# Attention kernel: value matmuls regrouped to 2, 2 and 4 tiles, and the work around them moved

**Trace summary.** How to read it: one execution, slowest core, us unless ns; L and a number is a source line. 1 busy time by engine, 2 the same in 40 slices (tenths; PEclk the granted TensorE clock), 3 DMA queues, 4 the chain that set the end, 5 groups by cost and what they waited for, 6 DMA issues and landing times.

```text
span 530.5 us, 6371 instructions
## 1 busy us (share of the span) xinstructions
PE 496.8 (94%) x2299; PEld 298.0 (56%) x2299; DVE 319.7 (60%) x593; ACT 251.0 (47%) x356; POOL 302.0 (57%) x166
## 2 busy tenths in 40 slices
PE   2999589889999999999999999999999999997997
PEld 2778457665554555554555545455555555543587
DVE  3926758575657575757566675757575656652323
ACT  2333884234545536463646465454646364635300
POOL 2601212128586858667775868586767767585800
PEclk9977699999999999999999999999999999996999
DMA  8000012434112011111111111111111111114305
GB/s 267 23 1 1 2 40 119 154 140 169 22 40 51 23 40 41 45 28 40 22 50 21 42 36 37 41 37 36 42 40 21 41 21 43 20 56 125 101 2 180
DMA packets 24005, 29.95 MB, mean 56 GB/s; under 512 B 10467, under 2 KB 17158, under 8 KB 23558
## 3 DMA queue, kind: packets, MB, share of 16 engines
q1 hardware_dynamic: 22822, 25.35, 16.9%
q0 software_dynamic: 1152, 4.19, 2.1%
HBM read 16.49 MB, written 8.65 MB: 47 GB/s over the span
## 4 chain that ended last, share of the span: by engine, by line
PE 62%; DVE 16%; ACT 13%; DMA 4%; issue 4%; SPq 1%; DVEq 0%
PE psO L1141 18%; DVE row_max L756 11%; PE psM L1021 10%; PE psS L1123 6%; PE psS L1111 5%; PE psM L1006 4%; ACT kk L575 3%; ACT kk L574 3%; PE psO L1154 3%; PE psS L1165 2%; PE psM L977 2%; ACT qq L573 2%; DVE psO L845 2%; PE psM L1165 2%; DVE k L747 2%
## 5 line engine op out<-in xcount | busy, mean ns | idle before, releaser
L456 POOL TENSOR_TENSOR acc<-acc,prob 128x1024 f32<-128x1024 f32 x96 | 228.7, 2383 | 68.3 <-ACT prob L617 63.2
L756 DVE TENSOR_REDUCE row_max<-psM 128x1 f32<-128x512 f32 x256 | 169.1, 688 | 53.9 <-PE psM L1021 50.0
L617 ACT ACTIVATE prob<-psS 128x1024 f32<-128x1024 f32 x128 | 130.9, 1024 | 121.5 <-PE psS L1123 121.1
L1141 PE MATMUL psO<-prob,v_raw 128*64 128x512 f32 x512 | 125.5, 612 | 0.0
L1021 PE MATMUL psM<-kk,qq 128*128 128x512 f32 x256 | 102.5, 433 | 5.7 <-DVE row_max L756 0.5
L1111 PE MATMUL psS<-qq,kk 128*128 128x512 f32 x256 | 84.1, 410 | 0.0
L1123 PE MATMUL psS<-qm,k 66*128 66x512 f32 x256 | 81.3, 399 | 0.0
L1021 PEld LDWEIGHTS psM<-kk,qq 128*128 128x128 f32 x256 | 44.8, 188 | 62.0 <-issue 30.4
L456 POOL TENSOR_TENSOR acc<-prob 128x1024 f32<-128x1024 f32 x16 | 37.8, 2362 | 47.6 <-ACT prob L617 47.6
L1141 PEld LDWEIGHTS psO<-prob,v_raw 128*64 128x64 f32 x512 | 31.4, 137 | 57.1 <-issue 47.5
L1111 PEld LDWEIGHTS psS<-qq,kk 128*128 128x128 f32 x256 | 46.2, 191 | 24.5 <-issue 14.6
(11 more groups left out here) (183 smaller groups left out, 551.7 us busy)
## 6 DMA issues: line engine op xcount, KB each, us to landing
qm<-qq SPq DMA_DIRECT2D x16, 256.0 KB, 2.9
v_d<-xnT POOLq DMA_DIRECT2D x8, 512.0 KB, 3.5
v_raw<-v_d SPq DMA_DIRECT2D x16, 256.0 KB, 2.9
wide<-weight_d SPq DMA_DIRECT2D x32, 128.0 KB, 2.8
x_sb<-in_x_dram SPq DMA_DIRECT2D x4, 512.0 KB, 6.7
base_d<-x_sb SPq DMA_DIRECT2D x1, 2048.0 KB, 8.5
wo_raw<-in_L_ffn_Wo_dram SPq DMA_DIRECT2D x2, 512.0 KB, 6.0
base<-base_d SPq DMA_DIRECT2D x1, 1024.0 KB, 9.7
```

What stands on the lines that cost most here:

```text
L456: nc.gpsimd.tensor_tensor(acc[:, u % 2, :], *ins, ALU.add).then_inc(sum_done, 1)
L617: act.activation(prob[:, s % NPB, :], psS[:, s % 2, :], ACT.Exp, scale=SCALE).then_inc(exp_done, 1)
L756: dve.reduce_max(row_max[:, m // NH, m % NH:m % NH + 1], unit_half(psM, m % NH), AX.X).then_inc(max_found, 1)
L1141: mm = pe.matmul(unit_half(psO, u % 2)[half * DH:(half + 1) * DH, :], v_raw[u % NS][:, t, :], unit_half(prob[:, (NT * u + t) % NPB, :], ha ...
```

**Starting point.**

| quantity | value |
|---|---|
| time of the profiled execution | 532.26 us |
| its span | 530.5 us |
| PE busy | 496.8 us (94%) |
| DVE busy | 319.7 us (60%) |
| POOL busy | 302.0 us (57%) |
| ACT busy | 251.0 us (47%) |
| mean granted clock | 0.965 |
| start of `turn_max` (line 1027) in three units | 227.55, 252.06, 276.57 us |
| TensorE busy from 252.06 to 276.57 us | 24.18 us of 24.51 |
| transfer of `neg_max` into `qm`: issue after the start of `turn_max` | 0.60 us |
| transfers into `qm`, issue to landing, median | 2.9 us |
| `turn_max` of the last unit starts | 472.64 us |
| the last four `pv_tile` end | 505.16 us |

**Task.**

```python
# B = 2, T = 1024, H = 8, DH = 64, TOPK = 3
s = sigmoid(x @ Ws); keep the three largest of each row's eight, the others are 0   # (b, t, h)
q, k, v = x @ Wq, x @ Wkv            # split into 8 heads of 64
attn = softmax(q * DH ** -0.5 @ k^T) # 1024 x 1024 for each batch and head
out  = attn @ v
proj = out @ Wo[h] + bo[h]           # per head, 256 columns
x    = x + sum over h of proj[h] * s[h]
```

**Change tried.** The four value tiles 4 to 7 of a unit, before issued as 4 and 5 behind tile 7 of the unit and 6 and 7 in the next unit, are all issued in the next unit behind its tile 1, with the denominators. The 16 `max_half` run in tiles 1 to 6, none in tile 0; `turn_max` and both halves of the projection stand behind the scores of tile 7. ScalarE keeps the maxima ahead of exponential 7 and does all the `keep_hi` behind it, with `keep_o_hi` of the previous unit ahead of them. There are six probability buffers for five. The output weights are fetched at the start of unit 14 and no longer at its end, and the last unit's sums are copied out of PSUM before they are scaled.

```diff
-    NPB = 5
+    NPB = 6
...
             for u in range(U):
+                if u == U - 2:
+                    sp.wait_ge(qk_done, NH * U)
+                    ... the two transfers into wo_raw, the one into base0 (from the end of the same iteration)
                 if u:
                     weigh(u - 1)
...
                 for t in range(NT):
-                    if t == 6 and u + 1 < U:
+                    if t == 7 and u + 1 < U:
                         keep_max(u + 1)
                     exp_tile(NT * u + t)
-                    if t >= 6 and u + 2 < U:
-                        keep_hi(u + 2, t - 6)
-                    if t == 0 and u >= 2:
-                        keep_o_hi(u - 2)
+                    if u == U - 1 and t < 4:
+                        split_wo_hi(t)
                     if t == 1 and u:
                         keep_den(u - 1)
-                    if u == U - 1 and t < 4:
-                        split_wo_hi(t)
-            keep_o_hi(U - 2)
+                    if t == 7:
+                        if u:
+                            keep_o_hi(u - 1)
+                        if u + 2 < U:
+                            for half in range(NH):
+                                keep_hi(u + 2, half)
+            act.wait_ge(pv_done, NT * U)
+            act.copy(o_last, unit_half(psO, (U - 1) % 2)).then_inc(last_kept, 1)
             keep_den(U - 1)
-            keep_o_hi(U - 1)
+            keep_o_hi(U - 1, o_last)
...
                 for m in range(NH * NT):
                     if more:
                         find_max(u + 1, m)
-                    if m == 3 and u >= 2:
-                        keep_o_lo(u - 2)
...
                 if more:
                     split_max(u + 1)
-                if u + 2 < U:
-                    for half in range(NH):
-                        keep_lo(u + 2, half)
                 if u:
                     scale_o(u - 1)
-            keep_o_lo(U - 2)
+                for half in range(NH):
+                    if u + 2 < U:
+                        keep_lo(u + 2, half)
+                    if half == 0 and u:
+                        keep_o_lo(u - 1)
...
             def max_half(v, m):
-                if m == 0:
-                    pe.wait_ge(kk_kept, NH * (v + 1))
+                if m < NH:
+                    pe.wait_ge(kk_kept, NH * v + m + 1)
+                    pe.wait_ge(q_lo_kept, NH * v + 1)
+                    pe.wait_ge(k_lo_kept, NH * v + m + 1)
+                if m == NT:
                     pe.wait_ge(q_lo_kept, NH * (v + 1))
-                    pe.wait_ge(k_lo_kept, NH * (v + 1))
...
-            GAPS = ((0, 0, 2), (0, 1, 1), (2, 0, 1), (0, 1, 2), (2, 0, 1), (0, 1, 2), (0, 0, 0), (0, 0, 0))
+            GAPS = ((0, 0, 0), (0, 0, 2), (2, 0, 1), (0, 1, 2), (2, 0, 1), (0, 1, 2), (2, 0, 0), (0, 0, 0))
...
                 for t in range(NT):
                     next_max(GAPS[t][0])
-                    if t == 6 and u + 1 < U:
-                        turn_max(u + 1)
                     score_pairs(u, t)
                     next_max(GAPS[t][1])
                     score_rest(u, t)
                     next_max(GAPS[t][2])
-                    if t >= 6 and u + 2 < U:
-                        if t == 6 and (u + 2) % B == 0:
+                    if t == 7 and u + 1 < U:
+                        turn_max(u + 1)
+                    if t == 7 and u + 2 < U:
+                        if (u + 2) % B == 0:
                             pe.wait_ge(wqk_split, 2 * ((u + 2) // B + 1))
-                        if t == 7:
-                            pe.wait_ge(max_kept, u + 2)
-                        project(u + 2, t - 6)
+                        project(u + 2, 0)
+                        pe.wait_ge(max_kept, u + 2)
+                        project(u + 2, 1)
...
                         if t == 1 and u:
-                            pv_tile(u - 1, NT - 2)
-                            pv_tile(u - 1, NT - 1)
+                            for late in range(NT // 2, NT):
+                                pv_tile(u - 1, late)
                             denominators(u - 1)
-                        if t > 1:
+                        if t in (3, 5):
                             pv_tile(u, t - 3)
                             pv_tile(u, t - 2)
-            pv_tile(U - 1, NT - 2)
-            pv_tile(U - 1, NT - 1)
+            for late in range(NT // 2, NT):
+                pv_tile(U - 1, late)
```

More of the change, by code:

```diff
@@ L136, in build @@
              ("wide", [P, HALF], F32)])
+        o_last = acc[:, 0, 0:HALF]
         base1 = wo_raw[:, :, :].rearrange("p h c -> p (h c)")[:, 0:NT * C].rearrange("p (t c) -> p t c", c=C)
@@ L264, in build @@
         o_done = sem("o_done")
+        last_kept = sem("last_kept")
         wo_landed = sem("wo_landed")
@@ L380, in _ @@
             for u in range(U):
+                if u == U - 2:
+                    sp.wait_ge(qk_done, NH * U)
+                    for part in range(2):
+                        sp.dma_start(wo_raw[part * DH:(part + 1) * DH, :, :], wo2.rearrange("h d c -> d h c")).then_inc(wo_landed, 16)
+                    sp.wait_ge(base_stored, 16)
+                    sp.dma_start(base0[:, :, :], base_d[:, 0:NT, :]).then_inc(base_fetched, 16)
                 if u:
@@ L392, in _ @@
                     copy_q(u + 2)
[L393 to L399, removed]
             sp.wait_ge(wo_hi_done, 4)
@@ L631, in keep_den, with keep_o_hi @@
                 act.copy(den_sb[:, :], unit_half(psO, 1 - w % 2)).then_inc(den_kept, 1)
-            def keep_o_hi(w):
+            def keep_o_hi(w, src=None):
                 h, b = divmod(w, B)
@@ L639, in keep_o_hi @@
                     act.wait_ge(base_stored, 16)
-                act.copy(o_hi[:, b, h, :], unit_half(psO, w % 2)).then_inc(o_hi_kept, 1)
+                act.copy(o_hi[:, b, h, :], unit_half(psO, w % 2) if src is None else src).then_inc(o_hi_kept, 1)
             for u in range(U):
                 for t in range(NT):
-                    if t == 6 and u + 1 < U:
+                    if t == 7 and u + 1 < U:
                         keep_max(u + 1)
                     exp_tile(NT * u + t)
-                    if t >= 6 and u + 2 < U:
-                        keep_hi(u + 2, t - 6)
-                    if t == 0 and u >= 2:
-                        keep_o_hi(u - 2)
+                    if u == U - 1 and t < 4:
+                        split_wo_hi(t)
                     if t == 1 and u:
                         keep_den(u - 1)
-                    if u == U - 1 and t < 4:
-                        split_wo_hi(t)
-            keep_o_hi(U - 2)
+                    if t == 7:
[6 more added lines that the diff above has]
+            act.copy(o_last, unit_half(psO, (U - 1) % 2)).then_inc(last_kept, 1)
             keep_den(U - 1)
-            keep_o_hi(U - 1)
+            keep_o_hi(U - 1, o_last)
         @block.vector
@@ L839, in weigh, with scale_o, keep_o_lo @@
                 dve.tensor_tensor(weight[:, :], rden[:, :], gate[:, :], ALU.mult).then_inc(weight_done, 1)
-            def scale_o(w):
+            def scale_o(w, sums=None):
                 dve.wait_ge(wide_fetched, 32 * (w + 1))
-                sums = unit_half(psO, w % 2)
+                sums = unit_half(psO, w % 2) if sums is None else sums
                 dve.tensor_tensor(sums, sums, wide[:, :], ALU.mult).then_inc(o_scaled, 1)
-            def keep_o_lo(w):
+            def keep_o_lo(w, src=None):
                 h, b = divmod(w, B)
                 dve.wait_ge(o_hi_kept, w + 1)
-                dve.tensor_tensor(o_lo[:, b, h, :], unit_half(psO, w % 2), o_hi[:, b, h, :], ALU.subtract).then_inc(o_done, 1)
+                dve.tensor_tensor(o_lo[:, b, h, :], unit_half(psO, w % 2) if src is None else src, o_hi[:, b, h, :], ALU.subtract).then_inc(o_done, 1)
             for u in range(U):
@@ L857, in _ @@
                         find_max(u + 1, m)
-                    if m == 3 and u >= 2:
-                        keep_o_lo(u - 2)
+                    if not more and m in (0, 3, 12, 15):
+                        split_wo((0, 3, 12, 15).index(m))
                     if m == 9 and u:
                         weigh(u - 1)
-                    if not more and m % 3 == 0 and m < 12:
-                        split_wo(m // 3)
                 if more:
                     split_max(u + 1)
-                if u + 2 < U:
-                    for half in range(NH):
-                        keep_lo(u + 2, half)
                 if u:
                     scale_o(u - 1)
-            keep_o_lo(U - 2)
+                for half in range(NH):
[3 more added lines that the diff above has]
+                        keep_o_lo(u - 1)
             def finish_pair(k):
@@ L885, in _ @@
             finish_pair(3)
-            scale_o(U - 1)
-            keep_o_lo(U - 1)
+            dve.wait_ge(last_kept, 1)
+            scale_o(U - 1, o_last)
+            keep_o_lo(U - 1, o_last)
             for k in range(4, NT):
@@ L1218, in _ @@
```

(11 more changed lines are left out.)

**Estimate beforehand.** TensorE was taken as nearly full in the 16 units, with a new wait for the copies behind the turn. Sum: 533.9 + 23.5 - 6.7 = 550.7 us; predicted 550 us, range 540 to 557 us.

**Outcome.** The edit cost 3.3% of the run time.

The kernel is slower: 556.86 us median over 11 runs (547.41 to 561.74) for 532.55 us (528.29 to 534.91, 10 runs). The ratio is 1.0326, 95% interval 1.0261 to 1.0392; it leaves out, on both sides, the runs more than 1.5% above the fastest of their kernel, so it is lower than the ratio of the medians. The profiled execution took 550.21 us with a span of 548.5 us, 18.0 us more than the 530.5 us of before.

What follows compares the result with a forecast made beforehand.

Steps and rivals of the forecast that it cites:

- The main cause: Behind the turn in each of 14 units: TensorE waits 1.7 us at max half 1 for ScalarE's and VectorE's copies.
- The unit was forecast at 26.0 us: One unit, turn to turn: 26.0 us, 1.5 more than before, adding 21 us over 14 units.
- the turn's wait for its last reduction: End of each unit: the turn of the maxima waits some 0.3 us for the last reduction.
- the two middle blocks: Middle of the unit: form unchanged, two blocks of 5.66 us each with max halves, score tiles and value tiles.
- The first unit: Start of the kernel: the first turn comes later, adding 2.5 us.
- The last unit and the end: Last unit: net 6.7 us shorter, from early output weights against a wait for the maxima; closing projection stays.
- one slow value group: Last unit: the half-clock stretch goes, in which eight value matmuls took 3.68 us and not 1.94.
- The early weights: Last unit: output weights land early, so its 3.92 us wait and the half-clock stretch go.
- the wait for the maxima's transfer: Last unit: its first scores wait about 2.5 us for the transfer of the maxima.
- a step that the prediction called unchanged: Very end of the kernel: the closing projection is bound by TensorE and stays.
- The saved switch: Each unit: one of four switches between value matmuls and the others goes, saving some 0.2 us.

**Why the prediction was right, and where its steps missed.**

**The main cause was named.** The prediction said that the copies behind the turn of the maxima (six on ScalarE, and VectorE's pieces behind them), with both projection halves in a row and no value matmuls behind them, would end later than TensorE reaches max half 1 (the second matmul for the maxima of the unit after), by 1.7 us in each of 14 units. The trace has a wait of 1.51 us of the matmuls in a unit (1.92 us of the weight load), 20.7 us in total, and it ends with VectorE's last piece of k. With value tiles 4 and 5 alone put back behind tile 7, and all else of the change kept, the kernel takes 516.9 us, beside 529.7 us of the kernel before on the same chip, and the unit 24.15 us for 25.55. With the copies of the projection ahead of those of the previous unit's sums, which shortens the chain by 0.47 us, the unit takes 24.95 us and the kernel 532.6 us. With the group of four alone put into the kernel before, it takes 566.6 to 575.7 us. The group of four takes away what covered the copies; that is the loss.

**The unit was forecast at 26.0 us and is 25.55 at full clock.** This term was mis-sized. The forecast had 1.5 us more than before, and 1.04 were measured. TensorE stood at max half 1 after 5.2 us, as forecast. ScalarE was done 5.45 us behind the turn (forecast 5.9) and VectorE at 6.53 (forecast 6.9), with its last three pieces back to back, so VectorE and not ScalarE set the end. For the turn's wait for its last reduction 0.3 us had been counted. The weight load of the turn does stand still for 0.34 us, but the turn's matmul starts only 0.07 us later than a matmul in the stream would. Against that, the two middle blocks took 5.68 and 5.85 us, forecast 5.66 each. What is left of the difference could not be given to a term.

**The clock was left out.** The sum had no cost for what a short wait does to TensorE's clock. In the profiled execution four units lose 1.62 us each, 6.5 us in all, at a granted clock of 0.94, and with that the units cost 20.8 us, by chance the 21 that were forecast. So it is partly luck that the forecast of 550 us meets the profiled 550.2; the median of 556.9 us lies at the very edge of the stated range, 540 to 557. With six useless matmuls in the wait the unit stays 25.53 us, the clock stays at 1.00 in the units, and the median is 541.4 us instead of 556.9. How much of the loss is clock differs from run to run. By the ratios to before, 1.0326 unfilled and 1.0221 filled, the fill takes back some 5.6 us, near the 6.5 of the trace; their intervals overlap by a little. By the medians, 24.3 us over before unfilled and 10.8 filled, it would be more than half of the loss. Those medians include runs of the changed kernel at a mean granted clock down to 0.937, of which no trace was kept (0.961 in the profiled one), so that larger share is not shown. The Trainium skill, "TensorE: Matmul & The Clock Gate", section "HAM oscillation — how this bites in real kernels", describes a loop whose waits send TensorE back to its half rate pass after pass. This case's trace agrees: the wait that ended at 419.7 us is followed by a stretch at a granted clock of 0.53, so nearly all of it at 1.2 GHz, the lower of the two levels, and so it goes in four units running.

**The first unit** was forecast to bring its turn 2.5 us later. From the turn before it to its own it took 22.0 us for 19.8, so 2.2 us.

**The last unit and the end** were forecast 6.7 us shorter and are 4.0. The terms that the forecast prices, 3.9 us of wait and 1.7 us of one slow value group against 2.5 us, come to 3.1 us. The rest has to be the whole stretch at half clock: before, the granted clock was 0.84 over the 32.5 us from the last turn to the end of the last value group, by which it cost up to 5.2 us, an estimate from these two numbers. The early weights did what was said: moved alone, they brought the kernel before to 520.2 us from 529.7. From the last turn to the end of the last value group it took 26.6 us for 32.5, so 5.9 us less; the wait for the maxima's transfer (1.75 us of the matmuls, 2.2 us of the weight load, forecast 2.5) was followed by a stretch at the lower clock, in which the group of four took 4.88 us and not 3.65:

```profile
497.38 0.70 PE L1130 MATMUL psS<-qm,k 66*128 66x512 f32 x2 [1.75 <-DMA qm<-neg_max]
...
499.32 4.88 PE L1148 MATMUL psO<-prob,v_raw 128*64 128x512 f32 x16
```

Of these 5.9 us, 2.0 were lost again at the very end, in a step that the prediction called unchanged. The rows are SyncE's last transfers and TensorE's last matmuls, before and then after:

```profile
524.36 4.40 SPq L411 DMA_DIRECT2D out_dram<-wo_raw  x8
...
526.86 0.28 PE L1165 MATMUL psO<-wo_lo,o_hi 64*128 64x256 f32 x2
```

```profile
542.89 0.28 PE L1172 MATMUL psO<-wo_lo,o_hi 64*128 64x256 f32 x2
...
542.91 3.81 SPq L413 DMA_DIRECT2D out_dram<-wo_raw  x8
```

Before, the last output tile was projected whole behind the others (`project_out(NT - 1, range(H))`), while the tiles ahead of it were stored; the end came 3.4 us behind the last matmul. The change has one more part, which the shortened diff does not show: the first seven heads of this tile are now projected ahead, and the last head of all four tiles follows at the very end. Eight stores leave in a row behind them, and the end comes 5.3 us behind the last matmul. In all traces, the three kernels with the old end have 3.4 us there, the four with the new end 5.3 to 5.4. The new end was not tried alone, and that the row of stores is what costs is read from the rows.

**The saved switch** of 0.2 us a unit was right in kind, and no run took it alone. The first pair of matmuls behind a value group takes 0.73 us, a later one 0.63. The Trainium skill, "TensorEngine Tiling (Array Packing)", section "Key Properties", says that a change of tiling mode drains the engine; the rows agree with a drain at the switch: the weight load behind a value group stands for 0.81 us with nothing that it waited for. It costs less than the matmuls were worth as cover.

**What to carry to other kernels.**

Before work on the busiest engine is merged into a larger group, look up what each piece was covering: here the switch was worth some tenths of a microsecond, and the wait that came to light 1.5 us of the matmuls, or 2.2 with the grouping alone. Where two engines hand a buffer back and forth, the chain's end behind its trigger (6.7 us here) and the work that the busiest engine has until it needs it (5.2 us) are the two numbers to compare. A change of several parts can hide a good one: with the value tiles kept in pairs, the rest of the change (the early weights and the turn behind tile 7 above all) gave 2.4%, and the group of four turned this into a loss of 3.3%.

**What the runs showed of the hardware that was not expected.**

A wait of only 1.9 us of TensorE's weight load (1.5 us of its matmuls), once in 25.5 us, was enough for the clock to fall to the lower level in some units and not in others: not in the first ten, then in each of the last four of the profiled execution, at 1.62 us each. With waits of 1.43 us no unit fell in the profiled execution; with 2.57 us twelve of 14 did; with the wait filled by matmuls none did. Why the same wait spares ten units and not the next four was not settled.
